# Eight graphs through attention, recurrence, pooling and convolution: the mask turned by DMAs, extra slots from a sorted list, a new order

## What was changed

The transposes by TensorE and the copies by ScalarE are replaced by eight transposing DMAs per graph, issued by SyncE, each from one tile of 128 source rows. The table for the extra slots becomes one list of keys, sorted from the largest down (a key holds the number of further slots and the tile), and both engines go down it and stop at the first tile without further slots. The costs, due times and offsets of the planner are new, and so is the order that it gives.

```diff
-            add("pe", 0.55, ("turn_edge", g, t), ("limit", g), ("extra", g - 1), due=due + TURN_EDGE,
-                turns=[(f"{g}.edgeT{t}", "b", ("edge_T", g, t))])
-            add("act", 1.05, ("edge_T", g, t), ("turn_edge", g, t), due=due + TURN_EDGE)
+            add("sp", 0.6, ("turn_edge", g, t), ("limit", g), ("extra", g - 1), due=due + TURN_EDGE, lag=3.5)
...
+                def turn_edge(g, t):
+                    sp.wait_ge(limited, g + 1)
+                    if g:
+                        sp.wait_ge(pool_done, g)
+                    sp.dma_start_transpose(edgeT[:, :, t * P:(t + 1) * P], edge[:, t, :]).then_inc(edge_turned, 16)
...
-                def edge_T(g, t):
-                    turn = f"{g}.edgeT{t}"
-                    if g:
-                        act.wait_ge(pool_done, g)
-                    nc.scalar.activation(edgeT[:, t, :], wait_filled(act, turn).bitcast(f16),
-                                         ACT.Copy).then_inc(empty(turn), 1)
...
-                    for n in range(TILES):
-                        last = nc.tensor.transpose(bank[:, n * P:(n + 1) * P], edge[:, n, t * P:(t + 1) * P],
-                                                   ident16[:, :])
-                    last.then_inc(full(turn), 1)
...
                 def counts(g):
                     turn = f"{g}.counts"
-                    wait_drained(pe, *(f"{g}.edgeT{t}" for t in range(TILES)))
+                    pe.wait_ge(edge_turned, 16 * TILES * (g + 1))
...
-                    pe.wait_ge(table_ready, 3 * (g + 1))
-                    more = pe.value_load(more_i[0:1, 0:1], min_val=0, max_val=(SLOTS - FIXED) * TILES)
-                    with pe.If(more > 0):
-                        for t in range(TILES):
-                            extra_ = pe.value_load(extra_i[0:1, t:t + 1], min_val=0, max_val=SLOTS - FIXED)
-                            first_ = pe.value_load(first_i[0:1, t:t + 1], min_val=0, max_val=(SLOTS - FIXED) * TILES)
-                            with pe.If(extra_ > 0):
-                                with pe.Fori(0, extra_) as k:
-                                    pe.wait_ge(extra_ready[g], first_ + (k + 1))
-                                    for j in range(HALVES):
-                                        pick_into(banks[j], t, j, onehot[:, 0, 0, :]).then_inc(picked[g][j], 1)
+                    pe.wait_ge(table_ready, g + 1)
+
+                    def tile_of(place, done):
+
+                        key = pe.value_load(sorted_i[0:1, place:place + 1], min_val=0, max_val=MOST_KEY)
+                        with pe.If(key > 2 * TILES - 1):
+                            tile, more = (key >> 1) & (TILES - 1), key >> 4
+                            with pe.Fori(0, more) as k:
+                                pe.wait_ge(extra_ready[g], done + (k + 1))
+                                for j in range(HALVES):
+                                    pick_into(banks[j], bass.ds(tile, 1), j,
+                                              onehot[:, 0, 0, :]).then_inc(picked[g][j], 1)
+                            if place + 1 < TILES:
+                                tile_of(place + 1, done + more)
+
+                    tile_of(0, 0)
...
                     if g and t == 2:
-                        for i in range(TILES):
-                            wait_filled(dve, f"{g - 1}.edgeT{i}")
+                        dve.wait_ge(edge_turned, 16 * TILES * g)
...
-                    link(nc.vector.tensor_tensor_scan(first_f[:, :], ones16[0:1, 0:TILES], slots_all[0:1, :], 0.0,
-                                                      ALU.mult, ALU.add))
-                    nc.vector.tensor_copy(extra_i[:, :], slots_all[0:1, :]).then_inc(table_ready, 1)
-                    nc.vector.tensor_copy(more_i[:, :], first_f[:, TILES - 1:TILES]).then_inc(table_ready, 1)
-                    nc.vector.tensor_tensor(first_i[:, :], first_f[:, :], slots_all[0:1, :],
-                                            op=ALU.subtract).then_inc(table_ready, 1)
+                    link(nc.vector.scalar_tensor_tensor(keys[:, :], slots_all[0:1, :], 2.0 * TILES, slotnum[0:1, 0:TILES],
+                                                        op0=ALU.mult, op1=ALU.add))
+                    nc.vector.max(out=sorted_i[:, :], in_=keys[:, :]).then_inc(table_ready, 1)
```

`extra` of VectorE is changed in the same way as that of TensorE. Of the planner's constants a few as examples:

```diff
-PERIOD, BEGIN, STEP, RECUR, LAYER = 265.5, 144.99, 2.55, 137.19, 72.84
-CHOOSE, SLOT, CONVOLVE, SLACK = 233.79, 3.84, -79.38, 0.01
-EDGE, EDGE1, RANK, TURN_EDGE = 73.23, -696.13, -7.62, 5.33
+PERIOD, BEGIN, STEP, RECUR, LAYER = 273.19, 194.13, 1.61, 130.32, 88.73
+CHOOSE, SLOT, CONVOLVE, SLACK = 237.71, 3.75, 15.46, 0.05
+EDGE, EDGE1, RANK, TURN_EDGE = 150.55, -1214.76, 60.31, 200.38
```

More of the change, by code:

```diff
@@ L40 @@
 PAIRS = TILES * FIXED // 2
-PERIOD, BEGIN, STEP, RECUR, LAYER = 265.5, 144.99, 2.55, 137.19, 72.84
-CHOOSE, SLOT, CONVOLVE, SLACK = 233.79, 3.84, -79.38, 0.01
-EDGE, EDGE1, RANK, TURN_EDGE = 73.23, -696.13, -7.62, 5.33
[L44 to L51, removed]
+MOST_KEY = (SLOTS - FIXED) * 2 * TILES + 2 * TILES - 1
+PERIOD, BEGIN, STEP, RECUR, LAYER = 273.19, 194.13, 1.61, 130.32, 88.73
+CHOOSE, SLOT, CONVOLVE, SLACK = 237.71, 3.75, 15.46, 0.05
+EDGE, EDGE1, RANK, TURN_EDGE = 150.55, -1214.76, 60.31, 200.38
+LATE, RAW, TABLE = 3, 4, -456.63
+OFFSETS = {"affine_a": 24.3, "affine_b": 153, "ahigh": 7.7, "blend": 21.8, "exp": 76.2, "extra": 129.5,
+           "gate_hn": 3.3, "gate_in": -183.3, "gather": 175.6, "keep": 16, "max": 8.8, "mix": 9.8, "onehot":
+           22.8, "output": 51.5, "prob_T": -13.5, "rank_T": -7.5, "relate": 161.7, "scale": -35.5, "scores":
+           -11.4, "split_h": 0.8, "state_low": 122.5, "tanh_r": 2.9, "turn_a": 54.3, "turn_b": 174.6,
+           "turn_recip": 10.7, "turn_state": -50.7, "values": 65.6, "weigh": 3.2, "x_scale": -90.5, "x_stats":
+           -23, "y_add": 16.4, "y_mean": 51.9, "y_stats": 32.5}
 RINGS = {"a": 4, "b": 3}
@@ L140, in normalise @@
         for j in halves:
-            add("dve", 1.6, (f"stats_{w}", g, j), after[j], due=due)
+            add("dve", 1.4, (f"stats_{w}", g, j), after[j], due=due)
         add("pool", 2.0, (f"rstd_{w}", g), (f"stats_{w}", g, 1), lag=LATE, due=due)
@@ L168, in begin @@
         for j in halves:
-            add("act", 1.7, ("affine_c", g, j), ("shift_c", g), due=due)
+            add("act", 1.5, ("affine_c", g, j), ("shift_c", g), due=due)
             add("pe", 0.6, ("turn_h", g, j), ("affine_c", g, j), ("idents", 0), due=due, turns=[(f"{g}.hxT{j}", "a", ("hx_T", g, j))])
@@ L195, in attend @@
                     add("sp", 0.6, ("raw", g, t), ("barred", g, t - 2), lag=RAW, due=due)
-                add("dve", 0.75, ("barred", g, t), ("raw", g, t),
+                add("dve", 0.7, ("barred", g, t), ("raw", g, t),
                     *(each("turn_edge", g - 1) if t >= 2 else [("edge", g - 1, t)]), due=due)
             start = [*both("v_keep", g), *both("x_add", g - 1), *(("stack", g, i) for i in heads)]
-            add("pe", 0.54, ("scores", g, s), *(start if s == 0 else [("masked", g, s - 1)]), due=due)
-            add("dve", 1.2, ("masked", g, s), ("scores", g, s), ("barred", g, t), ("turn_prob", g, s - WINDOWS, 1), due=due)
-            add("act", 1.2, ("exp", g, s), ("masked", g, s), due=due)
+            add("pe", 0.51, ("scores", g, s), *(start if s == 0 else [("masked", g, s - 1)]), due=due)
+            add("dve", 1.18, ("masked", g, s), ("scores", g, s), ("barred", g, t), ("turn_prob", g, s - WINDOWS, 1), due=due)
+            add("act", 1.17, ("exp", g, s), ("masked", g, s), due=due)
             for j in halves:
-                add("pe", 0.53, ("turn_prob", g, s, j), ("exp", g, s), ("prob_T", g, s - 1, j), due=due)
-                add("act", 0.54, ("prob_T", g, s, j), ("turn_prob", g, s, j), ("weigh", g, (s - RING) // HEADS, 1),
+                add("pe", 0.49, ("turn_prob", g, s, j), ("exp", g, s), ("prob_T", g, s - 1, j), due=due)
+                add("act", 0.52, ("prob_T", g, s, j), ("turn_prob", g, s, j), ("weigh", g, (s - RING) // HEADS, 1),
                     ("split", 0, LAYERS - 1), ("split_h", 0), due=due)
@@ L207, in attend @@
                 for k in range(2):
-                    add("pe", 1.1, ("weigh", g, t, k), *both("prob_T", g, s), ("y_add", g, t - 1), due=due)
+                    add("pe", 1.02, ("weigh", g, t, k), *both("prob_T", g, s), ("y_add", g, t - 1), due=due)
                 add("act", 1.15, ("edge", g, t), ("masked", g, s), *each("turn_edge", g - 1), due=due + EDGE)
@@ L215, in close @@
             add("dve", 0.12, ("recip", g, t), ("exp", g, HEADS * t + HEADS - 1), ("turn_recip", g, t - 2), due=due)
-            add("pe", 0.13, ("turn_recip", g, t), ("recip", g, t), ("weigh", g, t, 1), due=due)
-            add("act", 0.28, ("keep", g, t), ("turn_recip", g, t), ("output", g, t - 2), due=due)
+            add("pe", 0.35, ("turn_recip", g, t), ("recip", g, t), ("weigh", g, t, 1), due=due)
```

(72 more changed lines are left out.)

10 lines of the change are left out of this document (3 added, 7 removed).

## The computation

```python
h = relu(layernorm(x)); x = x + attention(h, adj)          # 4 heads, masked softmax
h = relu(layernorm(x)); x = x + gated_recurrence(h, adj)   # 3 layers, sums over A = (adj != 0)
h = relu(layernorm(x)); x = x + pooled(adj, h)
h = relu(layernorm(x)); x = x + relational(h, adj == 1)    # 2 convolutions

def pooled(A, X):
    mask = A != 0                                          # 0.8% of the entries are set
    vals, idx = top_k(where(mask, -arange(1024), -inf), 25)  # the first 25 neighbours
    feats = where(vals > -inf, X[idx], -inf)
    agg = feats.max(axis=2)
    agg = where(degree <= 25, maximum(agg, 0), agg)
    return relu(concatenate([X, agg]) @ W + b)
```

## Where the time went without the edit

| | before |
|---|---|
| median of 3 runs | 1977.23 us (1974.93 to 1981.75) |
| the profiled execution | 1974.87 us, span 1973.1 us |
| mean granted TensorE clock | 0.961 |
| TensorE (PE) busy | 1721.6 us, 87% |
| VectorE (DVE) busy | 1548.6 us, 78% |
| ScalarE (ACT) busy | 1228.4 us, 62% |
| GpSimd (POOL) busy | 432.9 us, 22% |
| chain that ended last, by engine | PE 57%, issue 14%, DVE 13%, ACT 6%, DMA 4%, POOL 4% |
| DMA engines, share of time | 17.1% |

### One profiled run, no edit

One profiled execution on the slowest core, in us unless ns is written; L12 is line 12 of the kernel. 1 busy time (PEld: TensorE's weight loads), 2 busy tenths in 40 slices (PEclk: granted clock), 3 DMA queues, 4 the chain that ended last, 5 costly groups with the idle time before them and its releaser, 6 DMA issues.

```text
span 1973.1 us, 38965 instructions
## 1 busy us (share of the span) xinstructions
PE 1721.6 (87%) x13881; PEld 977.6 (50%) x13881; DVE 1548.6 (78%) x3307; ACT 1228.4 (62%) x2257; POOL 432.9 (22%) x432
## 2 busy tenths in 40 slices
PE   2787799899987899899998789999998999898757
PEld 1553356355653456455663456545663556544114
DVE  3554699778987689887988589887998789785963
ACT  2884688368954589457874479556893688545102
POOL 5311011104410143102510035101521034101400
PEclk8898899999999899999999899999999999899988
DMA  7300310024100241004300142003400221000200
GB/s 226 94 2 11 96 45 2 11 46 138 54 12 1 54 141 43 12 2 128 108 2 11 41 128 69 2 12 86 129 23 11 44 97 55 1 1 1 86 1 11
DMA packets 55558, 100.68 MB, mean 51 GB/s; under 512 B 4800, under 2 KB 30656, under 8 KB 55360
## 3 DMA queue, kind: packets, MB, share of 16 engines
q1 hardware_dynamic: 55360, 98.07, 17.1%
HBM read 77.08 MB, written 4.19 MB: 41 GB/s over the span
## 4 chain that ended last, share of the span: by engine, by line
PE 57%; issue 14%; DVE 13%; ACT 6%; DMA 4%; POOL 4%; DVEq 2%; SPq 1%; POOLq 0%; ACTq 0%
PE AB L988 8%; PE G L1109 7%; PE AB L1050 7%; PE G L924 6%; PE G L1110 6%; PE AB L924 4%; PE O L1002 4%; DVE uT L1455 4%; PE AB L978 4%; DMA raw<-in_adj_dram 3%; POOL edge L712 3%; ACT masked L775 1%; ACT edgeT L846 1%; DVE masked L1297 1%; PE G L1179 1%
## 5 line engine op out<-in xcount | busy, mean ns | idle before, releaser
L1455 DVE TENSOR_TENSOR uT<-uT,G 128x512 f32<-128x512 f32 x752 | 500.8, 678 | 46.3 <-PE G L1110 44.5
L1109 PE MATMUL G<-onehot,high 128*128 128x512 f16 x776 | 303.4, 391 | 92.8 <-DVE uT L1455 64.8
L775 ACT ACTIVATE masked<-masked,negmax 128x1024 f32<-128x1024 f32 x256 | 296.0, 1156 | 59.5 <-DVE negmax L1297 57.6
L988 PE MATMUL AB<-ident,masked 128*128 128x128 f32 x2048 | 314.5, 277 | 18.4 <-ACT probT L786 11.1
L786 ACT ACTIVATE probT<-AB 128x512 f32<-128x512 f32 x512 | 304.0, 600 | 36.8 <-PE AB L988 30.8
L988 PEld LDWEIGHTS AB<-ident,masked 128*128 128x128 f32 x2048 | 245.9, 142 | 118.4 <-issue 35.4
L1110 PE MATMUL G<-onehot,low 128*128 128x512 f16 x776 | 303.1, 391 | 0.0
L712 POOL TENSOR_SCALAR edge<-raw 128x1024 uint8<-128x1024 int32 x64 | 239.1, 3736 | 236.7 <-DMA raw<-in_adj_dram 186.5
L1297 DVE CUSTOM_DVE_ANT_0 masked<-AB,edge 128x1024 f32<-128x1024 f32 x192 | 233.8, 1218 | 21.0 <-PE AB L988 16.8
L978 PE MATMUL AB<-stack 128*128 128x512 f16 x512 | 157.1, 389 | 40.3 <-DVE negmax L1297 29.9
L1109 PEld LDWEIGHTS G<-onehot,high 128*128 128x128 f16 x776 | 76.7, 99 | 220.7 <-issue 125.1
(11 more groups left out here) (181 smaller groups left out, 2717.5 us busy)
## 6 DMA issues: line engine op xcount, KB each, us to landing
raw<-in_adj_dram SPq DMA_DIRECT2D x128, 512.0 KB, 3.7
stack<-probT SPq DMA_DIRECT2D x128, 128.0 KB, 2.5
ah<-in_x_dram SPq DMA_DIRECT2D x8, 512.0 KB, 4.1
ax<-in_x_dram SPq DMA_DIRECT2D x8, 512.0 KB, 4.2
out_dram<-hc SPq DMA_DIRECT2D x8, 512.0 KB, 6.7
rows<-in_rows_dram SPq DMA_DIRECT2D x1, 320.0 KB, 4.7
probT<-in_wihT_dram SPq DMA_DIRECT2D x1, 192.0 KB, 4.6
probT<-in_whhT_dram SPq DMA_DIRECT2D x1, 192.0 KB, 4.6
```

What stands on the lines that cost most here:

```text
L775: nc.scalar.activation(masked[:, s % WINDOWS, :], masked[:, s % WINDOWS, :], ACT.Exp, scale=-1.0, bias=negmax[:, s:s + 1], accum_out=rowsu ...
L988: last = nc.tensor.transpose(PT[:, j, t * P:(t + 1) * P], masked[:, s % WINDOWS, m * P:(m + 1) * P], ident[:, :])
L1109: nc.tensor.matmul(bank, high[:, t, :], hot[:, half(j)], start=True, stop=False)
L1455: nc.vector.tensor_tensor(uT[:, half(j)], uT[:, half(j)], wait_filled(dve, turn), op=ALU.max).then_inc(empty(turn), 1)
```

## Measured

The kernel now needs 1.7% less time.

The kernel after takes 1942.24 us (median, 1937.44 to 1943.92), the kernel before 1976.08 us beside it: a ratio of 0.9825 with a 95% interval of 0.9801 to 0.9849, which is 34 us less. The profiled execution took 1942.66 us, with a granted TensorE clock of 0.965 against 0.961.

What follows compares the result with a forecast made beforehand. The prediction took TensorE, busy for 87% of the span, to bound the kernel where the change acts. Its sum was 1977 - 25 (turning) - 20 (list) + 5 (late DMAs) = 1937 us, range 1900 to 2010.

Steps and rivals of the forecast that it cites:

- 20 us for the list: Walk over eight tiles after the fixed slots: stopping the sorted list at the first empty place saves 20 us in all.
- 25 us for the turning: Turning of the mask: of 39 + 10 us of TensorE over eight graphs, about 25 us counted as saved.
- 5 us back for late DMAs: Eight transposing DMAs per graph: 5 us charged for graphs in which the turned mask comes late.
- 11 us for the last graph: Extra slot of the last graph: 2 to 3 us remain of 14, so 11 us saved.
- half covered: Holes at extra slots in two other graphs, taken as half filled; with the last graph 20 us in all.
- TensorE bounds the kernel: Where the change acts: TensorE busy for 87% of the span, one graph's pooling interleaved with the next one's attention.
- VectorE takes over as the limit: In the pooling: VectorE, 78% busy, becomes the limit, so only about 25 us of TensorE's turning time count.
- 8 to 12 us for eight: Eight DMAs of 256 KB per graph, issued one behind the other, estimated from a plain 512 KB load of 3.7 us.
- The 15 us: Room for the eight DMAs: from the first turned tile's copy (439.35) to the mask's supposed first overwrite (454.28).
- 10 us either way: The planner's new order for the whole kernel may give or take 10 us.
- The other side: Slower case: slow transposing DMAs delay the next graph's mask and the counts; about 2015 us, chance of slower 0.26.
- The danger named: Transposing DMAs several times slower than plain ones, 5 us each in a row, 40 us per graph: about 2015 us.

## Looking back

### Why the total came out right and its parts did not

Predicted were 1937 us; measured were 1942.24 us. The main cause of the gain is the sorted list: alone in the kernel before it brought 24 us (1949.52 against 1973.33 us, ratio 0.9871), and taken out of the kernel after it cost 28 of the 34 us (1970.23 us). The predicted terms were 20 us for the list, 25 us for the turning and 5 us back for late DMAs. Measured were 28 to 31 us for the list and 3 to 6 us for all the rest together. That these errors nearly cancelled in the sum is luck.

**The list, predicted at 20 us.** The mechanism was right: two engines read and branch over eight tiles for one slot, and nothing else is issued on them meanwhile. VectorE made 56 register loads of 0.30 us for it before and 12 with the list. It was mis-sized. I took 11 us for the last graph, which fits (10.8 us), and 9 us for two others together, "half covered". Cut by graph, the three parts with extra slots became 11.5, 12.4 and 10.8 us shorter. The walk sits in the instruction streams of TensorE and VectorE at once, so in the middle graphs, too, the work of the next graph stands behind it in the same streams and can't fill it. In the fourth graph VectorE was idle for 6.15 us before its one slot and 5.74 us after; in the kernel after it is 0.92 and 1.53 us. A part of the cost that the prediction doesn't have is the clock: over 20 us around this slot TensorE was granted 0.66 of its full clock, and 1.00 when the list alone was changed. How much of the gain that is wasn't separated.

**The turning, predicted at 25 us, less 5 for late DMAs.** This is the step that failed: that TensorE bounds the kernel, so that 25 of its 39 us with the mask are saved before VectorE takes over as the limit. TensorE did lose 25 us of busy time, and it bought nearly nothing. With every engine in exactly its old order and the DMAs in place of the matmuls and copies the kernel was 1.26% slower (2001.81 us), and with the new order but without the list it was 0.17% faster than before (1970.23 us, interval 0.33% to 0%). In the five parts without extra slots the kernel after is 2.3 us slower in all: TensorE was busy there for 1017.8 of 1093.6 us before and for 1002.5 of 1095.9 us after. So it gave up work and took idle time for it. With the old order it didn't even give up busy time (1720.3 against 1721.6 us): the granted clock was 0.942 instead of 0.961, and what was left to do took longer. So a busy share of 87%, or 93% in these parts, didn't say what taking work off this engine would save. Whether yet another order would turn the freed time into a shorter kernel is open.

**The DMAs, predicted at 8 to 12 us for eight, to fit into 15 us.** The size was nearly right: 3.3 us to landing, 1.29 us of SyncE for each, so eight in a row land within about 13 us (9.6 us from the first issue to the last in the last graph, and 3.2). The 15 us were misread: they run to the third write into the old mask (454.28), and the first, which has to wait, is at 449.92. The DMAs don't begin with the first copy either, but about 1 us after the largest degree is cast; in the kernel with the old order that left 26 us in six of seven graphs. What was left out is that SyncE issues in order and has other work. With the old order kept, sixteen copies for the next graph's attention stood between the transposes, the last five were issued 19 us after the first, and the overwrite of the mask waited 20.9 us over seven graphs for them. The kernel after has 34 us from the first transpose to the first overwrite, and nothing waits. The Trainium skill, "DMA: Bandwidth & Descriptors", section "Rules for kernel authors", advises to issue a DMA early and to wait on its semaphore late. These two runs agree, with 20.9 us of wait where the order left 26 us from the first issue to the overwrite and none where it left 34.

In another section of that page, "Latency and other measured facts", the Trainium skill gives 261 GB/s for a transposing DMA with a non-contiguous middle dimension. Here 2.1 MB of the last graph are issued in 10.9 us, 192 GB/s, and one DMA of 262,144 bytes keeps its issuer 1.29 us, 203 GB/s, so the measured rate is lower. Each of these eight lands 3.2 to 3.3 us after its issue, the last as soon as the first, so they don't pile up behind the issue.

**The order, allowed for with 10 us either way.** This is where the prediction was furthest off in size. The DMAs alone, with the planner's old constants, made the kernel 6.3% slower (2098.89 us); the same with the new constants takes 1970.23 us. That is 129 us for priorities and durations alone. The same DMAs in the untouched old order took 2001.81 us, so the order that the old constants gave cost about 100 us more than the old one, and the new constants gave one about 30 us better. The constants fit one set of stages: when eight stages per graph changed their engine, the same constants gave another order, with the waits for row maxima, states and accumulators all longer.

**Where the freed time went.** In the kernel after VectorE waits about 5 us per graph for GpSimd's reduction, and TensorE then about as long for a bank. This looked like the price, and moving the three small instructions out of the way took that wait away, but the time stayed at 1941.82 us: VectorE now waited 66.4 instead of 27.2 us for the adjacency tiles. Their load stands in SyncE's queue behind one that may only be issued when GpSimd has finished a tile. That this chain of GpSimd, SyncE and load sets the pace at this place is read from the trace; no run moved that load, and whether the kernel would then be faster is open. Which waits make up the 100 us of the ill-fitting order, and how the 25 to 27 us of the DMAs in the old order divide between the late overwrite and the lower clock, is open as well.

**The other side.** The danger named was transposing DMAs several times slower than plain ones, 5 us each in a row, for about 2015 us. They weren't: in a row they follow each other every 1.29 us. The kernel would have ended on the other side by another way, a planner with its old constants: with both the list and the DMAs it took 2060.11 us.

### What to carry to other kernels

Price a change that moves stages between engines in the same order first, and judge the remade order apart: here the first cost 25 to 27 us, and the second another 100 us or, with new constants, gained about 30 us. Before counting freed busy time of an engine as a gain, cut the span at an instruction that comes once per round, ask which rounds became shorter, and look at the granted clock: an engine that is freed of work can be granted less. Branches and loads of registers that several engines go through together are holes in all their streams; a list sorted so that the walk can stop early brought 24 us alone, where 21 us less busy time of the busiest engine (1700.5 us with the DMAs and the new order, without the list) brought 3.

### What the runs showed of the hardware

A transposing DMA of 256 KB within the on-chip memory landed in 3.3 us (median of 64; 3.1 to 5.2), a plain load of 512 KB in 3.7 us. Its packets were 248 bytes on average. It held SyncE for 1.29 us (median), against 0.33 to 0.6 us for most plain DMAs of the same kernel.

A load of a number into a register took 0.30 us on TensorE and on VectorE alike. A walk of the two engines over eight tiles with one extra slot, from the last fixed maximum to the pool matmuls, took 16.2 us, against 6.2 us for a list that ends after the first tile.

The granted clock of TensorE fell with its idle time: 0.934 in the run of 2098.89 us, against 0.961 before. Around one walk it was 0.66 over 20 us in which TensorE was busy for 8.60 us, and behind 5 us in which TensorE was busy for 1.92 us it was 0.51.
